# A transformer megakernel: one output projection moved within the score products, two of the next step's projections within the value products

**Profiler page.** One profiled execution on the slowest core, in us unless ns is written; L12 is line 12 of the kernel. 1 busy time (PEld: TensorE's weight loads), 2 busy tenths in 40 slices (PEclk: granted clock), 3 DMA queues, 4 the chain that ended last, 5 costly groups with the idle time before them and its releaser, 6 DMA issues. The chain is left out here.

```text
span 7432.5 us, 183616 instructions
## 1 busy us (share of the span) xinstructions
PE 5869.0 (79%) x76505; PEld 3457.9 (47%) x76767; DVE 5017.1 (68%) x7010; ACT 3228.9 (43%) x4225; POOL 3677.3 (49%) x2231
## 2 busy tenths in 40 slices
PE   5886888888888888888888888874796862788778
PEld 2333555555555555555555555543224541333333
DVE  3554777777777777777777787756657845666533
ACT  1443555555555555555555555541004521333212
POOL 2111667666667676766666677642104533333300
PEclk9997889898999998998989999986557975787789
DMA  1000101110111011111100111100000012000000
GB/s 44 1 1 6 43 26 29 35 35 26 29 37 33 26 31 38 29 29 33 38 26 26 37 32 29 29 16 1 4 0 12 5 46 20 1 1 1 1 11 11
DMA packets 99863, 163.61 MB, mean 22 GB/s; under 512 B 27131, under 2 KB 65173, under 8 KB 98342
## 3 DMA queue, kind: packets, MB, share of 16 engines
q1 hardware_dynamic: 97062, 147.61, 6.9%
q0 software_dynamic: 2048, 4.20, 0.6%
HBM read 38.51 MB, written 5.51 MB: 6 GB/s over the span
## 5 line engine op out<-in xcount | busy, mean ns | idle before, releaser
L1560 POOL TENSOR_TENSOR l_rn<-l_ssm,minus_half 128x16 f32<-128x16 f32 x384 | 1217.4, 3170 | 188.7 <-DVE l_ssm L1364 183.4
L1354 DVE TENSOR_TENSOR l_t<-l_qk,l_rot 128x1024 f32<-128x1024 f32 x768 | 1141.9, 1526 | 235.8 <-ACT l_qk L1472 229.1
L1142 PE MATMUL bank<-l_wqk,l_xa 128*128 128x512 f32 x1536 | 926.7, 747 | 60.0 <-issue 59.6
L1566 POOL TENSOR_TENSOR l_t<-l_t 128x512 f32<-128x512 f32 x384 | 536.2, 1396 | 532.6 <-DVE l_t L1354 532.6
L1371 DVE TENSOR_TENSOR l_t<-l_t,l_rn 128x1024 f32<-128x1024 f32 x384 | 624.9, 1627 | 76.2 <-POOL l_rn L1560 76.2
L1567 POOL TENSOR_TENSOR l_t<-l_t 128x512 f32<-128x512 f32 x384 | 675.8, 1760 | 0.0
L1575 POOL TENSOR_TENSOR l_pb<-l_pb,l_rr 128x1024 f32<-128x1024 f32 x194 | 451.6, 2328 | 402.6 <-DVE l_rr L1395 388.8
L1142 PEld LDWEIGHTS bank<-l_wqk,l_xa 128*128 128x128 f32 x1536 | 343.6, 239 | 524.2 <-issue 401.4
L1472 ACT ACTIVATE l_qk<-bank 128x512 f32<-128x512 f32 x768 | 447.4, 594 | 312.6 <-PE bank L1142 307.4
L1379 DVE TENSOR_REDUCE l_mx<-bank 128x8 f32<-128x512 f32 x386 | 248.2, 684 | 363.6 <-PE bank L1163 363.6
L1478 ACT ACTIVATE l_sq<-l_qk 128x1024 f32<-128x1024 f32 x384 | 405.9, 1057 | 143.3 <-DVE l_ss L1359 137.2
(11 more groups left out here) (557 smaller groups left out, 11683.1 us busy)
## 6 DMA issues: line engine op xcount, KB each, us to landing
l_vb<-l_va SPq DMA_DIRECT2D x192, 384.0 KB, 3.4
l_vb<-l_va SPq DMA_DIRECT2D x192, 96.0 KB, 3.2
l_wqk<-in_w_l_qk SPq DMA_DIRECT2D x48, 128.0 KB, 2.7
l_xa<-xT_all SPq DMA_DIRECT2D x48, 128.0 KB, 3.2
l_xa<-xT_all SPq DMA_DIRECT2D x48, 127.8 KB, 2.8
m0a_az<-in_c_alibi SPq DMA_DIRECT2D x4, 1024.0 KB
l_wv<-in_w_l_v SPq DMA_DIRECT2D x24, 128.0 KB, 3.6
l_wo<-in_w_l_o SPq DMA_DIRECT2D x6, 512.0 KB, 5.4
```

What stands on the lines that cost most here:

```text
L1142: pe.matmul(bank[:, t % 2, :], xa[:, t * P:(t + 1) * P], wqk[:, j, :], start=True, stop=True)\
L1354: ins = dve.tensor_tensor(per_head(to), per_head(qk[:, units, :]), table, ALU.mult)
L1560: pool.tensor_tensor(rn[:, h, :], ssm[:, h, :], chip.mhalf[:, 0:2 * LU], ALU.pow).then_inc(rn_ready[h], 1)
L1566: pool.tensor_tensor(t1[:, j % 2, units, lo], t1[:, j % 2, units, lo], t2[:, units, hi], ALU.add)
```

**Starting point.**

| | before |
|---|---|
| median of 3 runs | 7401.42 us |
| profiled execution: its own time | 7434.28 us |
| its span | 7432.5 us |
| PE busy | 5869.0 us (79%) x76505 |
| VectorE busy | 5017.1 us (68%) |
| ScalarE busy | 3228.9 us (43%) |
| GpSimd busy | 3677.3 us (49%) |
| mean granted TensorE clock | 0.857 of full speed |
| instruction queue of the DMA | 688 packets, 11.27 MB |

**Computes.**

```python
# x: (8, 512, 128); 16 heads of 64; windows of 32 tokens, each sees itself and the window before
for i in range(6):
    t = shift_tokens(x)                    # second half of the channels comes from the token before
    q, k, v = split(t @ Wqkv[i])           # 128 -> 3 * 1024
    q, k = l2norm(q) * qs, l2norm(k) * ks  # then rotary tables with a scale
    q, k = rotate(q), rotate(k)
    sim = einsum('bhwie,bhwje->bhwij', q, look_back(k)) * 8.0   # 32 queries x 64 keys per window
    attn = softmax(where(mask, -max, sim))
    out = einsum('bhwij,bhwje->bhwie', attn, look_back(v))
    x = out @ Wo[i] + x                    # 1024 -> 128
    h = layernorm(shift_tokens(x)) @ W1[i] + b1[i]
    a, gate = split(h)                     # 341 each
    x = (a * gelu(gate)) @ W2[i] + b2[i] + x
```

**Patch.** It changes the order of TensorE's work in the local layers and, to go with it, the order of ScalarE's copies; no product is added or left out. The last output projection of steps 0, 1 and 2 now stands between the two halves of the score products. The first two q/k products of step j+1 now stand before the second and the fourth quarter of step j's value products (for j under 3), and ScalarE copies them out before it copies the weighed values. The other two stay at the head of the step. In step 3 the three feed-forward products that stood ahead of the value products stand before their second, third and fourth quarters.

```diff
-                def scores():
+                def scores(between):
...
                     for g in range(2):
...
+                        if g == 0:
+                            between()
                     ins.then_inc(s_made, 1)
-                def weigh(j):
+                def weigh(j, between):
                     for g in range(2):
                         for a, v in enumerate((vb, va)):
+                            between(2 * g + a)
...
+                def ahead(t, j):
+                    if not prep or j == LPH:
+                        return
+                    if t == 0:
+                        if first:
+                            pe.wait_ge(w_in[j], l * 48 + 48)
+                        pe.wait_ge(v_kept, at.phase(j - 1))
+                    if t >= 2:
+                        pe.wait_ge(qk_kept[t - 2], at.phase(j))
+                    product(t, j)
+
+                def within_scores(j):
+                    if j == 0:
+                        project(3).then_inc(wo_half, 1)
+                    if j == 1:
+                        project(5)
+                    if j == 2:
+                        project(7).then_inc(wo_made, 1)
+
+                def within_weights(i, j):
+                    if j + 1 < LPH and i in (1, 3):
+                        ahead(i // 2, j + 1)
+                    if j == 3 and i == 1:
+                        pe.wait_ge(xg_ready, at.item(-1))
...
+                        gate(0, 0)
+                    if j == 3 and i == 2:
+                        linear(0, 1)
+                    if j == 3 and i == 3:
+                        gate(1, 6)
...
-                    if prep:
-                        if j == 0:
-                            pe.wait_ge(xa_in, n * 32 + 32)
...
-                        product(0, j)
-                        product(1, j)
+                    if prep and j == 0:
+                        pe.wait_ge(xa_in, n * 32 + 32)
...
+                        ahead(0, j)
+                        ahead(1, j)
                     if j == 0:
                         join(HC - 1, -2)
+                    ahead(2, j)
+                    ahead(3, j)
...
-                        scores()
-                    if j == 3:
...
-                        gate(0, 0)
-                        linear(0, 1)
-                        gate(1, 6)
+                        scores(lambda: within_scores(j))
...
-                        weigh(j)
+                        weigh(j, lambda i: within_weights(i, j))
...
                     if prep:
-                        keep(0, j)
-                        keep(1, j)
+                        if j == 0:
+                            keep(0, j)
+                            keep(1, j)
                         square(0, j)
                         keep(2, j)
                         keep(3, j)
...
                             act.activation(part, part, ACT.Exp).then_inc(p_exp[jh], 1)
+                    if prep and j + 1 < LPH:
+                        keep(0, j + 1)
+                        keep(1, j + 1)
```

More of the change, by code:

```diff
@@ L1196, in join @@
                         .then_inc(w2_used[c], 1)
+                def ahead(t, j):
[20 more added lines that the diff above has]
+                        pe.wait_ge(xg_ready, at.item(-1))
+                        if not first:
+                            pe.wait_ge(f_in, l * 48 + 48)
+                        if prep:
+                            pe.wait_ge(v_kept, at.phase(j))
+                        gate(0, 0)
[3 more added lines that the diff above has]
+                        gate(1, 6)
                 if first:
@@ L1205, in body @@
                     scoring, weighing = lagged(j, prep)
-                    if prep:
-                        if j == 0:
-                            pe.wait_ge(xa_in, n * 32 + 32)
[L1209 to L1213, removed]
-                        product(0, j)
-                        product(1, j)
+                    if prep and j == 0:
+                        pe.wait_ge(xa_in, n * 32 + 32)
+                        pe.wait_ge(hh_ready[1], at.item(-2))
+                        pe.wait_ge(ge_ready[2], at.item(-2))
+                        ahead(0, j)
+                        ahead(1, j)
                     if j == 0:
                         join(HC - 1, -2)
+                    ahead(2, j)
+                    ahead(3, j)
                     if j == 3:
@@ L1223, in body @@
                         ins.then_inc(sv_made, 1)
[L1224 to L1228, removed]
                     if scoring:
@@ L1253, in body @@
                             project(g)
-                        project(3).then_inc(wo_half, 1)
                     if j == 1:
                         project(4)
-                        project(5)
                     if j == 2:
                         project(6)
-                        project(7).then_inc(wo_made, 1)
                     if j == 3:
@@ L1278, in body @@
                         pe.wait_ge(q_kept, at.phase(j - 1))
-                        scores()
-                    if j == 3:
[L1281 to L1285, removed]
-                        gate(0, 0)
-                        linear(0, 1)
-                        gate(1, 6)
+                        scores(lambda: within_scores(j))
+                    else:
+                        within_scores(j)
                     if weighing:
@@ L1292, in body @@
                         apart(pe, chip)
-                        weigh(j)
+                        weigh(j, lambda i: within_weights(i, j))
+                    else:
+                        for i in range(4):
+                            within_weights(i, j)
                     if j == 2:
```

**After the run.** Faster: a run takes 0.76% less time than it did.

The changed kernel took 7359.14 us (median of 6 runs, 7329.14 to 7373.56) beside 7402.97 us for the kernel before on the same chip: a ratio of 0.9924, with a 95% interval of 0.99 to 0.9949. That is 0.8% faster, where 3.2% was forecast.

The account below looks back on a forecast made before the run. The prediction took TensorE as nearest its limit in the local layers, losing time mostly inside runs of small products. Its terms, 5 + 1.5 - 1.5 = 5 us an item, times 48 = 240 us, gave 7165 us, between 7020 and 7340 us.

Parts of the forecast that it names:

- the idle time inside the small products: TensorE's waits in the value and score products, 7.3 us an item, would shrink by about 5 us an item.
- these waits are the supply of instructions: The 211 waits of about 1.5 us come because 256 small instructions go by faster than the next ones arrive.
- fewer gaps would leave TensorE less at the 1.2 GHz level: After such waits TensorE's clock stands at 0.50 for a few microseconds; fewer gaps save one or two us an item.
- the transposes of p, which wait for the copy of q: With one projection fewer ahead, they lose up to 0.85 us in two steps, about 1.5 us an item.
- VectorE's rotation starts earlier: The rotation, which waited 2.37 us for two projections' copies, starts earlier, so the VectorE and GpSimd chain does not simply hold back the gain.
- the strongest way to the other side: Turn of k and transposes take back all savings, instruction waits only move; 1 us an item lost, 7450 us; slower: chance 0.09.
- The sum: Whole local-layer item: 5 + 1.5 - 1.5 = 5 us saved, times 48 items = 240 us.

**Why the prediction was right on the waits and wrong on the time.**

**The main cause.** The change took away the waits that it was forecast to take away on TensorE, and most of the gain was given back because it moved VectorE's first rotation under a multiplication of GpSimd. Started 2.4 us earlier in its step, the rotation ran beside GpSimd's scaling of the exponentials and took 4.06 us instead of 2.36. The rotation is the first link of a ring that sets the step: rotation and sum of squares on VectorE, square and copies of v and q on ScalarE, transposes and scores on TensorE, softmax and scaling on VectorE, next rotation; 18.61 us in one step, of 19.24 before. So TensorE, now faster itself, waited for the ring: 303.3 us in 3800 us for the copy of q, where it had stood 62.0 us. The test was to do GpSimd's multiplication on 4 of 64 columns only. The changed kernel then took 0.9586 of the kernel before, its ring 17.02 us, and the kernel before with the same cut took 0.9867: without the meeting the change gains 2.85% (about 208 us), with it 0.76% (about 56 us). The difference, some 150 us, is what was given back; the forecast was 240 us. It is a difference between two kernels, for the kernel before paid for this multiplication too, though less: at some of VectorE's scalings (1629 ns on average, 1410 with the cut), where the changed kernel pays at the rotations (1795 ns, 1529 with the cut), of which there are twice as many.

The Trainium skill, "SBUF — State Buffer", section "SBUF: two separate sides", says that VectorE and GpSimd share one pair of ports to SBUF as an exclusive lock, that a VectorE operation with two SBUF inputs takes it against a GpSimd operation that reads SBUF, and that whichever starts second is blocked until the first is done. The traces agree: the rotation has two SBUF inputs and lost 1.70 us, about the 1.83 us by which the multiplication outlasted its start (2583.97 to 2585.80).

**Point by point.**

- That the idle time inside the small products would shrink by about 5 us an item: right. Before, 319.6 us over 44 items are 7.3 us an item; after, 77.1 us over 44.9 items (3800 / 84.66 us, from one head of an item to the next) are 1.7 us. That is about 5.5 us less.
- That these waits are the supply of instructions: the runs bear it out. In the kernel before, where two waits follow each other in one run of small products, they stand 127 products apart, 254 instructions with the weight loads. The profile's instruction queue moved 11.27 MB in 688 packets, 16 KB each. The trace of the kernel before has the times of these packets: each of the 189 waits over 1 us ended between 1.15 and 1.60 us after one had landed, while only 8% of all the small products started that long after one. Wider products put between them, with no instruction left out, took three quarters of the wait away.
- That fewer gaps would leave TensorE less at the 1.2 GHz level: right in direction; that it saves one or two us an item did not show. The granted clock rose from 0.92 to 0.97 from 1000 to 4800 us, and a q/k product pass fell from 746 to 623 ns on average, 3.9 us for the 32 of an item. But other products became longer where they now stand (a pass of the output projection 648 ns, from 593), and TensorE's busy time an item fell only from 72.8 to 72.2 us.
- That the transposes of p, which wait for the copy of q, would lose about 1.5 us an item: far too small. The wait for q grew from 62.0 / 44 = 1.4 to 303.3 / 44.9 = 6.8 us an item, 5.3 us. The forecast counted only the projection that was taken from ahead of the transposes, not how late the copy of q would come. With GpSimd's multiplication cut in both kernels this wait was 38.8 us before the change and 119.7 us after it, so a part of its growth does not come from the meeting.
- That VectorE's rotation starts earlier, so that the chain through VectorE and GpSimd does not hold the gain back: this is the step that failed. The chain did hold the gain back. The earlier start was read as a gain without asking what else runs at that time: the rotation lost 1.70 us of length to GpSimd, and the ring through it was only 0.63 us shorter than before (18.61 of 19.24 us) in the step followed.
- That, on the strongest way to the other side, the turn of k and the transposes of p would take back all that is saved: half of it came. The transposes took back 5.3 us an item, but the turn of k, which had waited 66.9 us in 3800 us, waits no more; the kernel became 56 us faster, not slower.
- The sum: all waits of TensorE fell from 578.5 to 549.4 us in 3800 us, 0.9 us an item, and its busy time by about half a microsecond. Together these are the 1.4 us by which an item became shorter (86.08 to 84.66 us), where 5 us were forecast.

**What the wait for q was not.** It named ScalarE, which stood behind its one buffer for the squares. With a second buffer in the changed kernel the wait fell to 48.5 us, and the kernel took 0.9989 of the kernel before, slower than without it: the scaling then met the multiplication (2.80 us instead of 1.22), and TensorE waited 179.0 us for that instead. The waits for instructions stayed low (71.4 us), so they had not come back as the limit either.

**What stays open.** The three projections within the scores alone took 0.9923 of the kernel before, as much as the whole change, and the products within the value products (with the moved feed-forward products) 0.9962. They do not add up, and both lead into the same wait for q (218.4 and 120.7 us). In both the rotations are already held up in part (1665 and 1650 ns on average, beside 1525 before and 1795 in the whole change); how much of the missing gain this explains was not measured. A second buffer for the squares made the kernel before 0.9% faster and took the changed kernel's gain away; what it is worth by itself was not separated. And the cut takes work from GpSimd as well as the meeting; that GpSimd's next operation waits for the rotation with and without it (2.29 and 2.30 us) is the reason to put its effect down to the meeting.

**What to carry to other kernels.**

When a change lets an operation start earlier, look up in the trace what the other engines do at that new time, above all GpSimd when the operation is VectorE's on SBUF: here a start 2.4 us earlier was paid for with 1.7 us of length. When the engine that looks like the limit gets faster, follow the ring that goes through the other engines once round and add up its links; the idle time of the first engine moves to the place where it waits for that ring, and the wait that then shows need not name the link that is too long. And test a removal on the kernel before as well: only the pair of ratios tells what the change meets from what the removal is worth by itself.

**What the runs showed of the hardware.**

Runs of small products can outrun TensorE's supply of instructions: 254 instructions of 64 columns or less passed in about 2 us, and from the first product after one such wait to the first after the next it took 3.45 us (from 2526.68 to 2530.13 us in the kernel before). The Trainium skill, "Runtime: NRT & Kernel Launch", section "Instruction fetch mechanics", says that instructions come in blocks of 16 KB, 256 of them. The traces bear this out: packets of 16 KB, and waits 254 instructions apart. The same section says that the fetch is hidden because the sequencer is slower than the fill; here it was not, with 211 waits of about 1.5 us in 3800 us, and the measurement decides.
